# Turning and storing the result rows inside the last FFN turn

## The chip, the cores and the metric

The kernel runs on one core of one Trainium2 chip. The metric is the device time of one execution in microseconds. A core has TensorE (PE in the profile), VectorE (DVE), ScalarE (ACT), GpSimd (POOL) and SyncE (SP), which here only issues DMAs; they run side by side and wait for one another by semaphores.

## The reference

The input x is 4 batches of 1024 tokens of 128 channels in fp32. What is computed is a macaron block of three residual parts:

```
x = x + 0.5 * ffn(layernorm(x))       # f0
x = x + attention(layernorm(x))       # 16 heads, binarised weights
x = x + 0.5 * ffn(layernorm(x))       # f1, the same weights as f0

def ffn(x):                           # two layers
    for l in range(2):
        q, k, v = split(shift_token(x) @ wqkv[l])       # 8 heads of 64
        q, k = rotary(l2norm(q) * qs[l], l2norm(k) * ks[l])
        x = x + local_attention(q, k, v) @ wo[l]         # windows of 64 tokens, one back
        h = layernorm(shift_token(x)) * ln_g[l] + ln_b[l]
        a, g = split(h @ w1[l] + b1[l])                  # 341 hidden channels each
        x = x + (a * gelu(g)) @ w2[l] + b2[l]
    return x
```

shift_token takes half of the channels from the token before. The output has the shape of x, a row of 128 channels for each token.

## The kernel before

Activations are kept turned: channels on the 128 partitions, tokens along the free dimension. `m.X` [128, 4 x 1024] is the residual stream of the whole block, `m.xs` [128, 2, 4, 1025] the input of each of the two FFN layers, with one column of zeros ahead of each batch. Matrix multiplications accumulate in eight PSUM banks of 512 fp32 columns (`m.bank`).

The phases run one after the other, each a block with instruction streams for the five engines: setup, FFN f0, projections, attention, output, layer norm, FFN f1, store. Between phases `clear_semaphores` (L108) clears the phase's semaphores and puts a barrier over all engines.

`ffn_phase` (L372) goes over 16 tiles, eight tiles of 128 tokens (t) for each of two layers. One tile holds all four batches: tile t is the columns t x 128 to t x 128 + 127 of each batch. The work is software-pipelined by hand. `turns` (L463) calls `turn(n, f, x)` on each engine: n is the tile whose attention part runs, f the tile before it, whose FFN part (output projection to down projection) runs, x the tile after it, whose projections start. The order in each engine's turn is written out. The last call is `turn(None, tile(15), None)`: only the FFN part of the last tile is left, and nothing stands between its steps. In it the gated matmuls use separate bank pairs for each of the three chunks (`ag_banks(k, alone)`: banks 0 and 1, 2 and 3, 4 and 5), and the output projection, centring and down projection use bank 7, the variance bank 6. The head-wise part of the turn before it works in banks 2 to 5 (`pair(b)`: 2 and 3 for even batches, 4 and 5 for odd ones).

The steps of that last turn are, in the dependent order: `project_out` (PE, L559), `add_attention` (DVE, L872), `shift_tokens` (ACT, L724 and L725), `centre` (PE, L565), `square_centred` (ACT, L729), `variance` (PE, L572), `deviation` (ACT, L733 and L735), `scale_centred` (DVE, L877), `gated` for three chunks (PE, L580 and L582), `gelu` (ACT, L739), `gate` (DVE, L882), `project_down` (PE, L589), `add_gated` (DVE, L889 and L895). L889 writes the layer's output into the other half of `m.xs`; in the second layer L895 then adds half of it to `m.X`.

`store_phase` (L1611) turns `m.X` back into rows of tokens. Eight times TensorE turns four blocks of 128 x 128 into one bank (L1628), and VectorE copies the bank into `st_rows` (L1635). After every second copy SP issues one DMA of 512 KB, a batch (L1641), and it waits for all four at the end.

Of the kernel before, what the change touches and what calls it, by code (L numbers as in the profile page):

```python
# [100 lines left out]
def semaphore(nc, m, ctx, name):  # L101

    handle = ctx.enter_context(nc.semaphore(name))
    m.used_semaphores.append(handle)
    return handle
# [263 lines left out]
            last.then_inc(bias_mm, 1)  # L369


def ffn_phase(nc, m, name):  # L372
    ctx = ExitStack()
    with ctx:
        def sb(n, shape, dt=FP32):
# [45 lines left out]
         lv_ready, rstd_ready, hn_ready, w2_ready, out_done) = [sem(s) for s in per_it]  # L421
        a_ready, g_ready, gelu_done, u_ready = sem("a_ready"), sem("g_ready"), sem("gelu_done"), sem("u_ready")

        block = ctx.enter_context(nc.Block())

        qk_pair = m.psum[:, 0:2, :]

# [35 lines left out]
        def turns(engine, turn, before_layer=None):  # L463
            turn(None, None, tile(0))
            turn(tile(0), None, tile(1))
            for l in range(LAYERS):
                last = l == LAYERS - 1
                if before_layer is not None:
                    before_layer(l)
                with engine.Fori(0, NT - 2 if last else NT) as t:  # L470
                    def ahead(k):
                        it = t + (l * NT + k)
                        return Tile(l, t + k, it) if last else Tile(it // NT, it % NT, it)
                    turn(ahead(1), Tile(l, t, t + l * NT), ahead(2))
            turn(tile(LAYERS * NT - 1), tile(LAYERS * NT - 2), None)
            turn(None, tile(LAYERS * NT - 1), None)
# [4 lines left out]
        def _(pe):  # L481
# [103 lines left out]
            def project_down(f, alone=False):  # L585
# [4 lines left out]
                                            u[:, k, :], start=k == 0, stop=k == CH - 1)  # L590
                last.then_inc(w2_ready, 1)

            def turn(n, f, x):
                if n:
                    project_qk(n, 3)
                    turn_qk(n, 1)
                    turn_probs(n, 0)
                if f:
                    project_out(f)
                if n:  # L600
                    scores(n, 1)
                    outputs(n, 0)
                    project_v(n, 3)
                    turn_outputs(n, 0)
                if f:
                    centre(f)

                if x:
                    project_qk(x, 0)
                if n:  # L610
                    turn_qk(n, 2)
                    turn_probs(n, 1)
                if f:
                    variance(f, n)
                if n:
                    scores(n, 2)
                    outputs(n, 1)
                if x:
                    if f:
                        pe.wait_ge(lv_ready, f.now())  # L620
                    project_v(x, 0)
                if n:
                    turn_outputs(n, 1)
                if f:
                    if x:
                        pe.wait_ge(v_evicted, x.cur(0))
                    gated(f, 0, n is None)

                if x:
                    project_qk(x, 1)  # L630
                if n:
                    turn_qk(n, 3)
                    turn_probs(n, 2)
                if f:
                    gated(f, 1, n is None)
                if n:
                    scores(n, 3)
                    outputs(n, 2)
                if f:
                    gated(f, 2, n is None)  # L640
                if n:
                    turn_outputs(n, 2)

                if x:
                    project_qk(x, 2)
                    turn_qk(x, 0)
                if f:
                    project_down(f, n is None)
                if x:
                    project_v(x, 1)  # L650
                if n:
                    turn_probs(n, 3)
                if x:
                    scores(x, 0)
                if n:
                    outputs(n, 3)
                if x:
                    project_v(x, 2)
                if n:
                    turn_outputs(n, 3)  # L660
# [149 lines left out]
        def _(dve):  # L810
# [74 lines left out]
            def add_gated(f):  # L885
                x_out = m.xs[:, 1 - f.l, :, bass.ds(f.t * P + 1, P)]
                dve.wait_ge(x1_zero, 1)
                dve.wait_ge(w2_ready, f.now())
                nc.vector.scalar_tensor_tensor(x_out, G_BANK[:, :].rearrange("p (b t) -> p b t", b=B), m.b2_all[:, f.l:f.l + 1],  # L889
                                               x1[:, :, 1:P + 1], ALU.add, ALU.add).then_inc(out_done, 1)  # L890
                if f.l == LAYERS - 1:
                    x = m.X[:, :].rearrange("p (b t) -> p b t", b=B)[:, :, bass.ds(f.t * P, P)]
                    dve.wait_ge(x1_zero, 1)
                    dve.wait_ge(out_done, f.it + NT + 1)
                    nc.vector.scalar_tensor_tensor(x, x_out, 0.5, x, ALU.mult, ALU.add)  # L895

            def turn(n, f, x):
                if n:
                    rotate(n, 3)
                    sums(n, 3)  # L900
# [95 lines left out]
        def _(sp):  # L996
# [49 lines left out]
                    keep_values(x, 3)  # L1046

            turns(sp, turn)


def load_stacks(sp, scratch, Q, K, b, j, done):
# [556 lines left out]
                                               ALU.add, ALU.add).then_inc(added, 1)  # L1608


def store_phase(nc, m, a):  # L1611

    ctx = ExitStack()
    with ctx:  # L1614
        rows = ctx.enter_context(nc.sbuf_tensor("st_rows", [P, B * NT, C], FP32))
        back = semaphore(nc, m, ctx, "st_back")
        evicted = semaphore(nc, m, ctx, "st_evicted")
        stored = semaphore(nc, m, ctx, "st_stored")
        block = ctx.enter_context(nc.Block())
        N = B * NT // 4  # L1620

        @block.tensor
        def _(pe):
            for n in range(N):
                if n >= 4:
                    pe.wait_ge(evicted, n - 3)
                for i in range(4):
                    last = nc.tensor.transpose(m.bank[n % 4][:, i * P:(i + 1) * P], m.X[:, (4 * n + i) * P:(4 * n + i + 1) * P], m.ident[:, :])  # L1628
                last.then_inc(back, 1)

        @block.vector
        def _(dve):
            for n in range(N):
                dve.wait_ge(back, n + 1)
                nc.vector.tensor_copy(rows[:, 4 * n:4 * n + 4, :], m.bank[n % 4][:, :].rearrange("p (i c) -> p i c", i=4)).then_inc(evicted, 1)  # L1635

        @block.sync
        def _(sp):
            for b in range(B):
                sp.wait_ge(evicted, (b + 1) * NT // 4)  # L1640
                sp.dma_start(a["out"][b].rearrange("(t p) c -> p t c", p=P), rows[:, b * NT:(b + 1) * NT, :]).then_inc(stored, 16)  # L1641
            sp.wait_ge(stored, 16 * B)


def build(nc, a):
    ctx = ExitStack()
    with ctx:
# [48 lines left out]
            clear_semaphores(nc, m)  # L1696
        layernorm_phase(nc, m, "ln2", stream)
        clear_semaphores(nc, m)
        ffn_phase(nc, m, "f1")
        clear_semaphores(nc, m)  # L1700
        store_phase(nc, m, a)


def host_constants():
# [22 lines left out]
```

## Time and profile before

| | us |
|---|---|
| Three runs: lowest, median, highest | 2437.23, 2444.18, 2445.22 |
| The profiled execution, whole time | 2444.11 |
| Its span, from the first to the last instruction | 2441.1 |
| PE, DVE, ACT, POOL busy | 2267.7, 1802.2, 1502.4, 769.5 |
| Mean granted TensorE clock, of full speed | 0.969 |

Times of rows are microseconds from the start of the span. A row of the timeline gives start, busy time, engine, line, operation, what it writes and reads, and in brackets how long the engine had been idle and what released it. PEclk is the granted TensorE clock: 1.00 is 2.4 GHz and 0.50 is 1.2 GHz. The chain of waits follows the run back from its last instruction to what released each step.

### The profile page before, as it was taken

Reading aid. Unit: us, or ns where it says so; the run is one execution under the profiler, and the core shown is the slowest. Engines: PE = TensorE matmul, PEld = TensorE weight load, DVE = VectorE, ACT = ScalarE, POOL = GpSimd, SP = SyncE. Lnnn points to the kernel's source line nnn. Section 1 sums busy time; section 2 is a strip of 40 time slices with the busy share of each in tenths; the row PEclk is TensorE's granted clock in tenths of the full one; section 3 lists DMA queues with packets and bytes.
Section 4 is the critical chain, followed back from the end, with each engine's and each line's share of the span. In section 5 each row is a group of like instructions: output and inputs, shape, how many; then the busy total and the mean of one; then the engine's idle time right before and its main releaser. Section 6 shows DMA issues by size and latency. Waiting matters only on the chain. (4 is left out here: it accounts for less than half of the span.)

```text
span 2441.1 us, 49236 instructions
## 1 busy us (share of the span) xinstructions
PE 2267.7 (93%) x17324; PEld 1078.4 (44%) x17324; DVE 1802.2 (74%) x2550; ACT 1502.4 (62%) x1989; POOL 769.5 (32%) x692
## 2 busy tenths in 40 slices
PE   3899999999998879999999999997999999999996
PEld 2455555555555312222222222223555555555553
DVE  3677677677775489989989899925767777777773
ACT  2466666666665416767767677775666666666663
POOL 2534333343442350212112113004434434433430
PEclk9999999999999869999999999998999999999998
DMA  5221111111110160211211111002111111111111
GB/s 128 50 45 41 40 40 41 42 40 41 41 42 19 47 147 5 54 30 36 51 30 39 48 30 44 14 1 47 38 45 42 39 43 41 41 40 41 41 31 35
DMA packets 156681, 104.53 MB, mean 43 GB/s; under 512 B 105255, under 2 KB 132177, under 8 KB 154257
## 3 DMA queue, kind: packets, MB, share of 16 engines
q1 hardware_dynamic: 122000, 72.32, 12.6%
q0 software_dynamic: 32656, 29.30, 5.3%
q10 hardware_dynamic: 1904, 1.31, 0.2%
q8 instruction: 74, 1.21, 0.2%
q14 instruction: 47, 0.38, 0.1%
HBM read 34.68 MB, written 8.65 MB: 18 GB/s over the span
## 5 line engine op out<-in xcount | busy, mean ns | idle before, releaser
L1474 DVE TENSOR_REDUCE att_neg_half<-psum 128x1 f32<-128x512 f32 x1024 | 655.2, 685 | 32.2 <-PE psum L1375 30.1
L1449 ACT ACTIVATE att_probs<-psum 128x1024 f32<-128x1024 f32 x512 | 496.0, 1021 | 246.0 <-PE psum L1398 244.3
L956 POOL TENSOR_TENSOR f_rot<-f_rot 128x1024 f32<-128x1024 f32 x128 | 302.2, 2361 | 556.3 <-DVE f_rot L834 556.3
L829 DVE TENSOR_TENSOR f_rot<-psum,tab 128x1024 f32<-128x1024 f32 x128 | 156.8, 1225 | 270.9 <-ACT f_sq L676 201.1
L968 POOL TENSOR_TENSOR f_rot<-f_rot,f_rnorm 128x1024 f32<-128x1024 f32 x128 | 243.6, 1903 | 283.8 <-ACT f_rnorm L693 283.8
L1398 PE MATMUL psum<-Q,K 96*128 96x512 bf16 x1024 | 272.8, 389 | 11.3 <-issue 10.7
L492 PE MATMUL psum<-wqkv,f_hT 128*128 128x512 f32 (+1 forms) x512 | 252.1, 616 | 33.0 <-DMA f_hT<-xs 16.5
L1409 PE MATMUL psum<-att_probs,att_vq 128*9 128x512 f32 x2048 | 271.9, 603 | 0.6 <-ACT att_probs L1449 0.6
L1375 PE MATMUL psum<-Km,Qm 32*128 32x512 bf16 x704 | 167.4, 409 | 15.0 <-DVE psum L1506 13.1
L706 ACT ACTIVATE f_rot<-f_rot 128x1024 f32<-128x1024 f32 x128 | 135.3, 1057 | 70.5 <-DVE f_rot L849 69.8
L834 DVE TENSOR_TENSOR f_rot<-psum,tab 128x512 f32<-128x512 f32 x256 | 163.7, 681 | 0.0
L882 DVE SCALAR_TENSOR_TENSOR f_u<-psum,b_all,f_u 114x512 f32<-114x512 f32 x96 | 71.8, 748 | 122.0 <-ACT f_u L739 122.0
L849 DVE TENSOR_TENSOR f_rot<-psum,f_neg_max 128x1024 f32<-128x1024 f32 x128 | 156.8, 1225 | 4.3
L845 DVE TENSOR_REDUCE f_neg_max<-psum 128x8 f32<-128x1024 f32 x128 | 155.5, 1215 | 0.0
L840 DVE TENSOR_REDUCE f_ss<-f_sq 128x16 f32<-128x1024 f32 x128 | 154.7, 1209 | 0.0
L492 PEld LDWEIGHTS psum<-wqkv,f_hT 128*128 128x128 f32 x512 | 94.1, 195 | 136.4 <-issue 119.0
L507 PEld LDWEIGHTS psum<-ident,f_rot 128*128 128x128 f32 x1024 | 121.4, 143 | 69.1 <-issue 65.2
L543 PE MATMUL psum<-f_v_mix,f_probsT 128*64 128x65 f32 x2048 | 146.8, 224 | 2.2 <-ACT f_probsT L711 2.2
L739 ACT ACTIVATE f_u<-psum,b_all 114x512 f32<-114x512 f32 x96 | 66.0, 688 | 131.1 <-PE psum L582 130.8
L543 PE MATMUL psum<-f_v_cur,f_probsT 128*64 128x65 f32 x2048 | 146.7, 224 | 0.0
L1375 PEld LDWEIGHTS psum<-Km,Qm 32*128 32x128 bf16 x704 | 37.5, 91 | 246.1 <-DVE att_neg_half L1474 226.1
L1398 PEld LDWEIGHTS psum<-Q,K 96*128 96x128 bf16 x1024 | 81.7, 99 | 138.1 <-issue 52.8
(149 smaller groups left out, 3723.6 us busy)
## 6 DMA issues: line engine op xcount, KB each, us to landing
f_v_mix<-f_v_cur SPq DMA_DIRECT2D x256, 130.0 KB, 2.2
f_qkT<-f_qkT SPq DMA_DIRECT2D x128, 128.0 KB, 2.3
Q<-qk_parts POOLq DMA_DIRECT2D x16, 576.0 KB, 2.3
K<-qk_parts POOLq DMA_DIRECT2D x48, 192.0 KB, 8.7
f_hT<-xs SPq DMA_DIRECT2D x128, 64.0 KB, 2.1
qk_parts<-prj_parts SPq DMA_DIRECT2D x16, 256.0 KB, 4.7
Qm<-qk_parts POOLq DMA_DIRECT2D x40, 64.0 KB, 2.2
Km<-qk_parts POOLq DMA_DIRECT2D x80, 32.0 KB, 2.4
```

Of the source, the lines that this page charges most:

```text
L492: last = nc.tensor.matmul(qk_pair[:, i, :], hT[:, b, :], m.wqkv[:, bass.ds(n.l, 1), i * INNER:(i + 1) * INNER].rearrange("p a n -> p (a n) ...
L543: last = nc.tensor.matmul(pair(b)[WIN * w:WIN * (w + 1), h // 4, (h % 4) * (FD + 1):(h % 4 + 1) * (FD + 1)], probsT[b % 2][:, h, WIN * w:W ...
L829: nc.vector.tensor_tensor(rot[b][:, :].rearrange("p (q h d) -> p q h d", q=2, h=FH), qk, one, ALU.mult)
L834: last = nc.vector.tensor_tensor(dst[:, :, :, 32 * i:32 * i + 32], qk[:, :, :, 32 - 32 * i:64 - 32 * i], two[:, :, :, 32 * i:32 * i + 32], ...
L849: nc.vector.tensor_tensor(rot[b][:, :].rearrange("p (j a n) -> p a j n", j=PAIRS, a=2), pair(b).rearrange("p a (j n) -> p a j n", j=PAIRS) ...
L956: nc.gpsimd.tensor_tensor(rot[b][:, :], rot[b][:, :], rot2[b % 2][:, :], ALU.add).then_inc(add_done, 1)
L968: nc.gpsimd.tensor_tensor(qk, qk, rnorm[:, b, :].unsqueeze(2).broadcast_to([P, 2 * FH, FD]), ALU.mult).then_inc(k_ready, 1)
L1375: last = nc.tensor.matmul(bank[:, :], Qm[q.slot(ahead)][rows, qt * P:(qt + 1) * P], Km[q.slot(ahead)][rows, kc * 512:(kc + 1) * 512], star ...
L1398: last = nc.tensor.matmul(e_slot(e)[:, h % 2, :], K[q.slot()][:, h, kt * P:(kt + 1) * P], Q[q.slot()][:, h, qc * 512:(qc + 1) * 512], star ...
L1409: last = nc.tensor.matmul(O[32 * h:32 * h + DH + 1, :], vq[q.slot(ahead)][:, kt, h, :], probs[u % 2][:, h, :], start=kt == 0, stop=kt == N ...
L1449: nc.scalar.activation(probs[u % 2][:, 2 * e:2 * e + 2, :], e_slot(e), ACT.Exp, scale=float(DH) ** -0.5).then_inc(e_done, 1)
L1474: last = nc.vector.tensor_reduce(neg_half[:, q.slot(ahead), row, kc:kc + 1], bank[:, :], AX.X, ALU.max, negate=True)
```

## The change

`ffn_phase` gets an argument `out`, given for f1 only. There the last turn is another function on TensorE and VectorE, `last_turn`. TensorE turns the tiles 0 to 6 of `m.X` back into rows between its own steps, four blocks (one for each batch) into one of the banks 2 to 5 (`turn_back`), and VectorE copies each bank to `rows` (`keep_rows`), which is the half of `m.xs` that held the input of the second layer. SP waits for seven copies and then issues four DMAs, one for each batch, of 896 tokens each. The last tile is turned and copied after `x_done`, a semaphore that the last L895 raises, and stored by one DMA of 256 KB. TensorE waits for the seven copies ahead of the second gated chunk, whose banks they free. The store phase and the clearing and barrier ahead of it are gone.

```diff
@@ -369,7 +369,7 @@
             last.then_inc(bias_mm, 1)
 
 
-def ffn_phase(nc, m, name):
+def ffn_phase(nc, m, name, out=None):
     ctx = ExitStack()
     with ctx:
         def sb(n, shape, dt=FP32):
@@ -421,7 +421,17 @@
          lv_ready, rstd_ready, hn_ready, w2_ready, out_done) = [sem(s) for s in per_it]
         a_ready, g_ready, gelu_done, u_ready = sem("a_ready"), sem("g_ready"), sem("gelu_done"), sem("u_ready")
 
+
+
+        early = NT - 1
+        rows = m.xs[:, LAYERS - 1, :, 1:T + 1].rearrange("p b (t c) -> p b t c", t=NT)
+        turned_back, rows_ready, x_done, stored = (
+            sem(i) for i in ("turned_back", "rows_ready", "x_done", "stored"))
+
         block = ctx.enter_context(nc.Block())
+
+        def row_bank(t):
+            return m.bank[2 + t % 4]
 
         qk_pair = m.psum[:, 0:2, :]
 
@@ -590,7 +600,38 @@
                                             u[:, k, :], start=k == 0, stop=k == CH - 1)
                 last.then_inc(w2_ready, 1)
 
+            def turn_back(t):
+                if t >= 4:
+                    pe.wait_ge(rows_ready, t - 3)
+                for b in range(B):
+                    last = nc.tensor.transpose(row_bank(t)[:, b * P:(b + 1) * P], m.X[:, (b * NT + t) * P:(b * NT + t + 1) * P], m.ident[:, :])
+                last.then_inc(turned_back, 1)
+
+            def last_turn(f):
+                pe.wait_ge(ot_evicted, f.cur(B - 2))
+                pe.wait_ge(out_done, f.it + NT)
+                turn_back(0)
+                turn_back(1)
+                project_out(f)
+                turn_back(2)
+                turn_back(3)
+                centre(f)
+                turn_back(4)
+                variance(f, None)
+                turn_back(5)
+                turn_back(6)
+                gated(f, 0, True)
+                pe.wait_ge(rows_ready, early)
+                gated(f, 1, True)
+                gated(f, 2, True)
+                project_down(f, True)
+                pe.wait_ge(x_done, 1)
+                turn_back(NT - 1)
+
             def turn(n, f, x):
+                if out is not None and n is None and x is None:
+                    last_turn(f)
+                    return
                 if n:
                     project_qk(n, 3)
                     turn_qk(n, 1)
@@ -892,9 +933,33 @@
                     x = m.X[:, :].rearrange("p (b t) -> p b t", b=B)[:, :, bass.ds(f.t * P, P)]
                     dve.wait_ge(x1_zero, 1)
                     dve.wait_ge(out_done, f.it + NT + 1)
-                    nc.vector.scalar_tensor_tensor(x, x_out, 0.5, x, ALU.mult, ALU.add)
+                    last = nc.vector.scalar_tensor_tensor(x, x_out, 0.5, x, ALU.mult, ALU.add)
+                    if isinstance(f.t, int) and f.t == NT - 1:
+                        last.then_inc(x_done, 1)
+
+            def keep_rows(t):
+                dve.wait_ge(turned_back, t + 1)
+                nc.vector.tensor_copy(rows[:, :, t, :], row_bank(t).rearrange("p (b c) -> p b c", b=B)).then_inc(rows_ready, 1)
+
+            def last_turn(f):
+                keep_rows(0)
+                keep_rows(1)
+                add_attention(f)
+                keep_rows(2)
+                keep_rows(3)
+                keep_rows(4)
+                keep_rows(5)
+                scale_centred(f)
+                keep_rows(6)
+                for k in range(CH):
+                    gate(f, k, True)
+                add_gated(f)
+                keep_rows(NT - 1)
 
             def turn(n, f, x):
+                if out is not None and n is None and x is None:
+                    last_turn(f)
+                    return
                 if n:
                     rotate(n, 3)
                     sums(n, 3)
@@ -1046,6 +1111,13 @@
                     keep_values(x, 3)
 
             turns(sp, turn)
+            if out is not None:
+                sp.wait_ge(rows_ready, early)
+                for b in range(B):
+                    sp.dma_start(out[b, 0:early * P, :].rearrange("(t p) c -> p t c", p=P), rows[:, b, 0:early, :]).then_inc(stored, 16)
+                sp.wait_ge(rows_ready, NT)
+                sp.dma_start(out[:, early * P:, :].rearrange("b p c -> p b c"), rows[:, :, early, :]).then_inc(stored, 16)
+                sp.wait_ge(stored, 16 * (B + 1))
 
 
 def load_stacks(sp, scratch, Q, K, b, j, done):
@@ -1608,40 +1680,6 @@
                                                ALU.add, ALU.add).then_inc(added, 1)
 
 
-def store_phase(nc, m, a):
...
 def build(nc, a):
     ctx = ExitStack()
     with ctx:
@@ -1696,9 +1734,7 @@
             clear_semaphores(nc, m)
         layernorm_phase(nc, m, "ln2", stream)
         clear_semaphores(nc, m)
-        ffn_phase(nc, m, "f1")
-        clear_semaphores(nc, m)
-        store_phase(nc, m, a)
+        ffn_phase(nc, m, "f1", a["out"])
 
 
 def host_constants():
```

## Rows read from the trace of the kernel before

**Rows 1.** The chain of waits that ended last: start us, us, what.
```profile
2434.79 0.60 DVE st_rows L1635
```

**Rows 2.** Instructions in order of time, the end: start us, us, engine line [idle before].
```profile
2427.47 0.75 DVE L889 SCALAR_TENSOR_TENSOR xs<-psum,b_all,f_x 128x512 f32<-128x512 f32 x1 [1.29 <-PE psum L589]
2428.34 0.69 DVE L895 SCALAR_TENSOR_TENSOR X<-xs,X 128x512 f32<-128x512 f32 x1
2429.85 3.86 PE L1628 MATMUL psum<-ident,X 128*128 128x128 f32 x32 [2.48 <-PEq L118]
2430.51 4.88 DVE L1635 COPY st_rows<-psum 128x512 f32<-128x512 f32 x8 [1.48 <-PE psum L1628]
2431.83 4.22 SPq L1641 DMA_DIRECT2D out<-st_rows  x4
```

**Rows 3.** Waits of SP's queue, last 17 us: waiter <- awaited: us in total, times, longest.
```profile
SPq L1614 <- DMA out<-st_rows: 4.6, 1, 4.6
```

**Rows 4.** Stretches of the last turn and the store phase: busy us, PEclk, DMA share, GB/s.
```profile
2404.00:2407.00 3.00, 3.00 (x5) 1.35 (x4) 0.00 (x0) 0.28 (x1) 0.00 (x0) 0.50 0.00 0
2408.00:2410.00 2.00, 0.43 (x2) 0.00 (x0) 0.69 (x1) 0.72 (x2) 0.00 (x0) 1.00 0.00 0
2411.00:2420.00 9.00, 6.15 (x7) 1.59 (x6) 0.69 (x1) 3.20 (x4) 0.00 (x0) 0.50 0.00 0
2422.00:2427.00 5.00, 5.00 (x13) 1.82 (x11) 2.25 (x3) 1.38 (x2) 0.00 (x0) 1.00 0.00 0
2429.85:2433.71 3.86, 3.86 (x32) 3.41 (x32) 3.20 (x6) 0.00 (x0) 0.00 (x0) 1.00 0.24 68
2434.00:2438.00 4.00, 0.00 (x0) 0.00 (x0) 1.39 (x3) 0.00 (x0) 0.00 (x0) 1.00 1.00 282
```

**Rows 5.** Instructions in order of time, the last turn of f1.
```profile
2401.70 0.66 PE L552 MATMUL psum<-ident,f_o 128*128 128x128 f32 x4 [1.04 <-DVE f_o L860]
2403.04 5.40 PE L559 MATMUL psum<-f_oT,w_all 128*128 128x512 f32 x8 [0.69 <-ACT f_oT L717]
...
2410.59 1.92 PE L565 MATMUL psum<-f_h,centre 128*128 128x512 f32 x2 [2.15 <-ACT f_h L725]
...
2413.20 2.07 PE L572 MATMUL psum<-f_hn,mean_ones 128*128 128x512 f32 x2 [0.69 <-ACT f_hn L729]
...
2416.69 0.69 DVE L877 TENSOR_TENSOR f_hn<-psum,f_hn 128x512 f32<-128x512 f32 x1 [7.46 <-ACT f_hn L735]
2417.44 2.05 PE L580 MATMUL psum<-f_hn,w_all 128*114 128x512 f32 x2 [2.17 <-DVE f_hn L877]
...
2421.21 0.69 ACT L739 ACTIVATE f_u<-psum,b_all 114x512 f32<-114x512 f32 x1 [3.25 <-PE psum L582]
```

**Rows 6.** The same operations in an ordinary turn before it.
```profile
2363.51 3.60 PE L559 MATMUL psum<-f_oT,w_all 128*128 128x512 f32 x8
...
2371.19 1.02 PE L565 MATMUL psum<-f_h,centre 128*128 128x512 f32 x2
...
2386.07 1.11 PE L580 MATMUL psum<-f_hn,w_all 128*114 128x512 f32 x2 [1.78 <-DVE f_u L882]
...
2388.08 0.69 ACT L739 ACTIVATE f_u<-psum,b_all 114x512 f32<-114x512 f32 x1 [1.11 <-PE psum L582]
```

**Rows 7.** One stretch of the last turn of f0, columns as in rows 4.
```profile
797.00:799.00 2.00, 1.31 (x3) 0.50 (x2) 0.00 (x0) 1.59 (x2) 0.00 (x0) 0.50 0.00 0
```

**Rows 8.** DMA issues over the whole span: count, KB each, median us to landing.
```profile
K<-qk_parts POOLq DMA_DIRECT2D x48, 192.0 KB, 8.7
...
out<-st_rows SPq DMA_DIRECT2D x4, 512.0 KB, 4.3
...
att_w<-binary_weights SPq DMA_DIRECT2D x1, 256.0 KB, 2.4
```

**Rows 9.** The store line's four DMAs: duration, first and last start; to landing.
```profile
L1641 SPq DMA_DIRECT2D out<-st_rows x4: 372/400/637, 2431.8 to 2435.4; - x4
...
DMA to landing us min/median/max: 3.3/4.3/5.2
```

More of the change, by code:

```diff
@@ L1608, in _ @@
                                                ALU.add, ALU.add).then_inc(added, 1)
-def store_phase(nc, m, a):
[L1613 to L1642, printed above, removed]
 def build(nc, a):
```

## The prediction

> **What bounds the kernel now.** I read the chain of waits first, because it says what ends the run. It reports the store phase alone: the last piece is the copy of turned rows on VectorE at 2434.79 [rows 1]. Behind it there is only the wait of SP's queue for the four output DMAs, 4.6 us [rows 3]. The timeline then shows what stands ahead: the last write of X (L895) ends at 2428.34 + 0.69 = 2429.03, and the first transpose of the store phase starts 0.8 us later, after the barrier [rows 2]. From 2429.03 to the end of the span, 2441.1, are 12.0 us in which nothing is computed that the result needs beyond 32 transposes and eight copies. The DMA engines bound the larger part of it: in 2434 to 2438 their share is 1.00 at 282 GB/s with no matmul running [rows 4]. The four DMAs are 512 KB each [rows 8], issued between 2431.8 and 2435.4 and landing 3.3 to 5.2 us after issue [rows 9].
>
> The third thing to see is the clock in the last FFN turn. While TensorE waits for ScalarE and VectorE there, the granted clock is 0.50 (1.2 GHz) in 2404 to 2407, back at 1.00 in 2408 to 2410, 0.50 again from 2411 to 2420, then 1.00 [rows 4]. The turn is one dependent chain, so each slow matmul in it is on the path.
>
> **The tail.** The change takes away the clearing of semaphores, the barrier, the 32 transposes in a row, the eight copies in a row and the four full-size DMAs. Left behind the last X write are one step each: four transposes, one copy, one 256 KB DMA.
> - Wake-up of PE 0.1, four transposes with their latency 0.66 (L552, the same shape [rows 5]).
> - A VectorE pass over 512 elements of a partition 0.69 (as L895, which also writes strided tiles of 128 [rows 2]), hand-offs 0.05.
> - The DMA. The first store of 512 KB landed after 3.3 us [rows 9]; at 282 GB/s its bytes take 1.9, so 1.4 is fixed; 256 KB then take 0.9 + 1.4 = 2.3. A load of 256 KB took 2.4 [rows 8]. I take 2.4; the bounds are 2.3 and, if it shares the engines with others as the last store did, 5.2 [rows 9]; the farthest row for a DMA of this size is 8.7 for 192 KB [rows 8].
> - From landing to the end of the span 0.5 (2435.4 + 5.2 = 2440.6 against 2441.1 [rows 9]).
>
> Sum 4.4 against 12.0: **7.6 us less**.
>
> **The early stores.** They wait for seven copies. The seventh stands right behind L877 on VectorE, which ends at 2417.4 in the old timeline [rows 5]. So 7/8 of 2.1 MB, 1.8 MB, leave from there on, 6.5 us at 282 GB/s [rows 4]. With the faster turn below they run from about 2415 to 2422 and the last store goes out at about 2425. Nothing else uses SP's queue: it has no step in a turn without a following tile, nor has POOL. If the rate were half, the last store would wait some 4 us.
>
> **The added work in the turn.** 28 transposes at 3.86/32 = 0.12 us [rows 4] and seven copies of 0.69, step by step:
> - Rows 0 and 1 (8 transposes, 0.97) go between the last turning of outputs, which ends issuing about 2402.2, and the output projection at 2403.04 [rows 5]. The 0.8 us gap does not hold them with hand-over: 0.2 late. Bounds: 0, and 1.2 at the slow clock.
> - Rows 2 and 3 (0.97) lie in the wait for x1 and the shifted copies, which is 2410.59 - 2408.44 = 2.15 us. Nothing.
> - Row 4 (0.5) lies in the 0.69 wait for the square [rows 5]. Nothing.
> - Rows 5 and 6 (0.97) lie between variance and the first gated matmul, 2.17 us [rows 5]. The copy of row 5 is queued ahead of L877 on VectorE: ready 0.7 after the variance, done 1.4 after it, when ScalarE's two passes are done too (2416.69 - 2415.27 = 1.42 [rows 5]). Nothing at the full clock, 0.4 at the slow one. The seventh copy is ahead of the first gate and hides under the gated matmuls and the table load; PE's wait for it stands ahead of the second gated pair, done some 0.7 us after L877 when the first pair takes 2.
> Sum: **0.2 more**.
>
> **The clock.** This is the term with the widest bounds. The clock fell after TensorE had done only the output matmuls, four transposes and the first projection matmuls between two gaps; these gaps now hold 0.97 us of transposes each. Do transposes keep the clock up? In the store phase nothing but transposes ran, and the clock stayed at 1.00 through them and in 2434 to 2438 behind them [rows 4]. So I take it that it stays at 2.4 GHz through the turn. An ordinary turn gives the prices: projection 3.60 against 5.40, two matmuls alone about 1.11 against 1.92 (centre) and 2.07 (variance), and from the first gated matmul to the first gelu 2388.08 - 2386.07 = 2.01 against 2421.21 - 2417.44 = 3.77 [rows 5, 6]. That is 1.80 + 0.81 + 0.96 + 1.76 = **5.3 less**. Bounds: 5.3 less, and 9.5 more if the clock stays down all the way (worked out below).
>
> **Total.** 7.6 + 5.3 - 0.2 = 12.7 us. The profiled execution took 2444.11 (span 2441.1 and 3.0 around it), as the median of the runs, 2444.18: 2444.1 - 12.7 = **2431.4**.
>
> **Rivals.**
> - *The clock falls a little earlier.* In the last turn of f0, the same code, it was at 0.50 already in 797 to 799, where the projection starts [rows 7]; the added transposes come too late to prevent that. Then the eight transposes cost 1.0 more and part of the projection is slow before the dense work brings the clock back: 0.5 (at most 1.8 and the rest of the 1.2 above). 2431.4 + 1.5 = 2432.9. For it: one of the two last turns in this trace. Against: nothing; it changes little.
> - *The clock goes as before*, because the gaps left are still long enough. Then only the tail counts: 7.6 less, 0.2 and 0.4 more, 2444.1 - 7.0 = 2437.1. For it: centre alone, then 0.69 of waiting, was followed by 0.50. Against: each gap is now about half as long.
> - *The clock stays down from the first added transpose to the end* (the slower side). Place: the whole last turn. Price at half speed, by 0.43 more for a matmul of 512 columns (3.60/8 = 0.45 at full speed [rows 6]): rows 0 and 1, 1.2; projection 8 x 0.85 = 6.8 against 5.4, 1.4; row 5 ahead of L877, 0.4; second and third gated pairs, eight matmuls, 3.4; the down projection, whose first four matmuls (3.4) no longer hide under gelu, gate and hand-offs (0.69 as L739, 0.75 as L889 [rows 2, 5], and 0.16), 1.8, and its last two, 0.85; the last four transposes, 0.45. Together 9.5, less 7.6: 1.9 more, 2446.0. It is slower as soon as the slow clock adds over 7.6, which takes all of the turn. Against it is the store phase's clock, and that 2417 to 2420 of dense gated work brought it back before.
> - *The last store is late*, because the early ones are slower than 282 GB/s or because a read from xs, one element off a tile's start, is. 5.2 to 8.7 in place of 2.4: 2434.2 to 2437.7.
>
> The Trainium skill (TensorE: Matmul & The Clock Gate, Part 4: PE-mode transpose) says that transposes do not count as busy time of TensorE in the way that matmuls do and that the full clock does not engage for them. That speaks for the second and third rivals, 2437.1 and 2446.0; the trace as far as it goes contradicts it, with 3.86 us of transposes alone at a granted clock of 1.00 [rows 4].
>
> **How the numbers follow.** Chances: the forecast 0.50, earlier fall 0.22, clock as before 0.12, late store 0.07, clock down throughout 0.04, anything else 0.05. The three runs of before lie between 2437.2 and 2445.2, so an execution can differ by some us for other reasons. The range goes from 2426 (5 below the forecast for that spread) to 2438, which takes in the clock as before. 0.3%, 7.3 us, is about what a measurement of this kernel can tell from none: faster is below 2436.8. That takes in the forecast, the earlier fall, most of the late store, and not quite half of the second rival: 0.85. Same 0.12, slower 0.03.
>
> **What would show it.** Right: the added transposes at 0.12 apart around the projection; a projection of 3.6 us, centre and variance of 1.0 to 1.1; PEclk 1.00 (or one slow stretch early) in the last turn; the last X write near 2424 of the span; four early DMAs issued near 2415 and landed before the last is issued; span end 4.4 us behind the last X write. Wrong: a PEclk of 0.50 in the gated matmuls, a projection starting over 0.5 us behind the last output eviction, VectorE's L877 waiting for a row copy, a last DMA that lands more than 3.3 us after issue, or a stretch ahead of the last turn that has changed by more than 1 us.

## The result and the profile after

The change makes the kernel faster: 2428.71 us median of seven runs (2426.44 to 2437.32) against 2444.17 (2437.23 to 2448.99, seven runs). The ratio is 0.9947, 95% interval 0.993 to 0.9965, or 13.0 us (8.6 to 17.1); the two medians lie 15.5 apart. The forecast was 2431.4, 12.7 less than before, and 2.7 above the median measured. The profiled execution took 2426.44 with a span of 2424.1, 17.0 under the span of before; the two more runs of the changed kernel further down had medians of 2428.76 and 2428.93.

The timeline of the changed kernel, from the last turning of outputs on (start us, us, engine line, in brackets the idle time before it). L562 is the old L552, L569 the projection, L575 centre, L582 variance, L590 the gated matmuls, L936 the last write of X, L607 the new transposes, L942 the copies, L1117 and L1119 the stores. The rows of weight loads are left out:

```profile
2397.83 0.66 PE L562 MATMUL psum<-ident,f_o 128*128 128x128 f32 x4 [1.04 <-DVE f_o L901]
2398.32 1.04 PE L607 MATMUL psum<-ident,X 128*128 128x128 f32 x8
...
2399.20 3.68 PE L569 MATMUL psum<-f_oT,w_all 128*128 128x512 f32 x8
...
2402.71 1.04 PE L607 MATMUL psum<-ident,X 128*128 128x128 f32 x8
...
2405.03 1.13 PE L575 MATMUL psum<-f_h,centre 128*128 128x512 f32 x2 [1.28 <-ACT f_h L766]
...
2406.85 1.12 PE L582 MATMUL psum<-f_hn,mean_ones 128*128 128x512 f32 x2 [0.25 <-ACT f_hn L770]
...
2407.81 1.04 PE L607 MATMUL psum<-ident,X 128*128 128x128 f32 x8
...
2408.45 0.69 DVE L942 COPY xs<-psum 128x512 f32<-128x512 f32 x1 [1.12 <-PE psum L607]
...
2409.39 0.69 DVE L918 TENSOR_TENSOR f_hn<-psum,f_hn 128x512 f32<-128x512 f32 x1 [0.25 <-ACT f_hn L776]
2410.00 0.68 DVE L942 COPY xs<-psum 128x512 f32<-128x512 f32 x1
2410.14 1.11 PE L590 MATMUL psum<-f_hn,w_all 128*114 128x512 f32 x2 [1.29 <-DVE f_hn L918]
2410.71 3.66 SPq L1117 DMA_DIRECT2D out<-xs  x4
...
2412.15 0.69 ACT L780 ACTIVATE f_u<-psum,b_all 114x512 f32<-114x512 f32 x1 [1.49 <-PE psum L592]
```

This answers [rows 5]. The added transposes fill part of every gap of TensorE, and the steps are near the prices of the ordinary turn [rows 6]: projection 3.68 (5.40 before), centre 1.13 (1.92), variance 1.12 (2.07), first gated matmul to first gelu 2412.15 - 2410.14 = 2.01 (3.77). The end:

```profile
2419.27 0.69 DVE L936 SCALAR_TENSOR_TENSOR X<-xs,X 128x512 f32<-128x512 f32 x1
2420.02 0.65 PE L607 MATMUL psum<-ident,X 128*128 128x128 f32 x4 [1.72 <-DVE X L936]
2420.71 0.69 DVE L942 COPY xs<-psum 128x512 f32<-128x512 f32 x1 [0.75 <-PE psum L607]
2421.43 0.38 SPq L1119 DMA_DIRECT2D out<-xs  x1
```

X is written at 2419.96, the copy is done at 2421.40, and the store of 256 KB is the last thing. SP's waits (us in total, times, longest), as [rows 3]:

```profile
SPq L374 <- DMA out<-xs: 1.9, 1, 1.9
```

The stores (first the four early ones, then the last), as [rows 9]:

```profile
L1117 SPq DMA_DIRECT2D out<-xs x4: 420/859/1392, 2410.7 to 2413.0; - x4
...
DMA to landing us min/median/max: 3.1/4.8/5.7
```

```profile
L1119 SPq DMA_DIRECT2D out<-xs x1: 380/380/380, 2421.4 to 2421.4; - x1
...
DMA to landing us min/median/max: 2.3/2.3/2.3
```

And the whole of the last turn, from the last reciprocal to the end of the write of X (columns as in [rows 4]):

```profile
2396.84:2419.96 23.12, 17.65 (x62) 8.81 (x62) 10.52 (x17) 8.40 (x11) 0.00 (x0) 1.00 0.28 79
```

PEclk is 1.00 over all of it. From here on "the turn" is this stretch, which can be found in every kernel: 2400.71 to 2429.03 before, 28.3 us; 23.1 now. "The tail" is from there to the end of the span: 12.0 us before, 4.1 now. Together 13.1 of the 17.0 us. The other 3.9 lie ahead of the last turn, which starts at 2396.84 in place of 2400.71, where the code has not changed.

### The profile page after: what moved, and what is told of

Same layout as the page of the kernel before. It is cut to its first block and busy times, and to the rows that moved or that the text cites. A ratio compares the mean times of both kernels' runs of the same rounds, so it can differ in the third digit from the quotient of the medians.

```text
span 2424.1 us, 49214 instructions
## 1 busy us (share of the span) xinstructions
PE 2260.1 (93%) x17324; PEld 1076.9 (44%) x17324; DVE 1802.5 (74%) x2550; ACT 1502.0 (62%) x1989; POOL 768.5 (32%) x692
## 5 line engine op out<-in xcount | busy, mean ns | idle before, releaser
L1546 DVE TENSOR_REDUCE att_neg_half<-psum 128x1 f32<-128x512 f32 x1024 | 655.1, 684 | 30.1 <-PE psum L1447 28.1
L502 PE MATMUL psum<-wqkv,f_hT 128*128 128x512 f32 (+1 forms) x512 | 251.4, 614 | 32.6 <-DMA f_hT<-xs 16.5
L1470 PE MATMUL psum<-Q,K 96*128 96x512 bf16 x1024 | 271.4, 387 | 11.1 <-issue 10.5
L509 PE MATMUL psum<-wqkv,f_hT 128*128 128x512 f32 (+1 forms) x256 | 142.6, 639 | 0.0
```

Source lines behind the costliest of these rows:

```text
L502: last = nc.tensor.matmul(qk_pair[:, i, :], hT[:, b, :], m.wqkv[:, bass.ds(n.l, 1), i * INNER:(i + 1) * INNER].rearrange("p a n -> p (a n) ...
L1470: last = nc.tensor.matmul(e_slot(e)[:, h % 2, :], K[q.slot()][:, h, kt * P:(kt + 1) * P], Q[q.slot()][:, h, qc * 512:(qc + 1) * 512], star ...
L1546: last = nc.vector.tensor_reduce(neg_half[:, q.slot(ahead), row, kc:kc + 1], bank[:, :], AX.X, ALU.max, negate=True)
```

## The experiments

Each kernel ran beside the kernel before on the same chip: e1 to e4 on one, e5 to e8 on a second, e9 to e12 on a third. For each the profile tells the turn and the tail; its ratio to the kernel before carries the rest.

**e1: the transposes alone.** The kernel before, with its store phase, and this in f1's last turn:

```diff
+            def turn_idle(t):
+                for b in range(B):
+                    nc.tensor.transpose(m.bank[2 + t % 4][:, b * P:(b + 1) * P], m.X[:, (b * NT + t) * P:(b * NT + t + 1) * P], m.ident[:, :])
+
+            def last_turn(f):
+                pe.wait_ge(ot_evicted, f.cur(B - 2))
+                pe.wait_ge(out_done, f.it + NT)
+                turn_idle(0)
+                turn_idle(1)
+                project_out(f)
+                turn_idle(2)
+                turn_idle(3)
+                centre(f)
+                turn_idle(4)
+                variance(f, None)
+                turn_idle(5)
+                turn_idle(6)
+                gated(f, 0, True)
...
```

Nobody reads what these transposes write.

> The kernel before with its store phase kept, and the 28 transposes of tiles 0 to 6 added in the gaps of f1's last turn on TensorE alone, into banks that nobody reads. Theory (transposes in the gaps keep the granted clock at 2.4 GHz): PEclk 1.00 through the last turn; from the start of the last output turning (L552) to the end of the last X write 22.1 us in place of 27.3 (2429.03 - 2401.70), as in the changed kernel (2419.96 - 2397.83 = 22.1); the store phase still 12.0; the time some 5 us under the kernel before (ratio 0.998). Rival A (the turn got shorter by something else in the change, not by the transposes on TensorE): 27.3 stays, ratio 1.000. Rival B (transposes don't count for the clock): clock 0.50 in the projection and the gated matmuls, 27.3 plus 0.2 to 1.5, ratio 1.0 to 1.001.

Measured: ratio 0.9989 (0.9975 to 1.0004), an interval that takes in no gain at all, so that the timeline has to decide. The turn took 24.7 us, 2404.89 to 2429.60. VectorE's reciprocal and write of X, and three stretches of the turn:

```profile
2404.89 0.21 DVE L882 RECIPROCAL f_rden<-psum 128x8 f32<-128x8 f32 x1 [1.53 <-PE psum L543]
...
2428.91 0.69 DVE L920 SCALAR_TENSOR_TENSOR X<-xs,X 128x512 f32<-128x512 f32 x1
```

```profile
2404.89:2406.00 1.11, 0.12 (x1) 0.12 (x2) 0.97 (x3) 0.00 (x0) 0.00 (x0) 1.00 0.00 0
2406.04:2409.45 3.41, 3.41 (x14) 2.89 (x14) 0.00 (x0) 1.88 (x2) 0.00 (x0) 0.50 0.00 0
2409.45:2429.60 20.15, 15.66 (x49) 7.12 (x48) 5.08 (x7) 6.52 (x9) 0.00 (x0) 1.00 0.00 0
```

The clock fell once, for 3.4 us, just ahead of the first added transposes, and then stayed at 1.00 through centre, variance and the gated matmuls. Without a copy or a DMA, the transposes made the turn 3.6 us shorter than the 28.3 of the kernel before. Rivals A and B both fall by this turn. The size expected (5.2) was missed by the early fall, 1.6.

The tail was 12.8. In it the clock fell to 0.50 shortly before the store phase and came back while TensorE did nothing but the 32 transposes, which run from 2430.42 to 2435.52:

```profile
2430.42:2433.20 2.78, 2.78 (x13) 2.78 (x14) 1.38 (x2) 0.00 (x0) 0.00 (x0) 0.50 0.02 6
2433.40:2435.50 2.10, 2.10 (x20) 1.88 (x18) 2.10 (x4) 0.00 (x0) 0.00 (x0) 1.00 0.67 185
```

So here transposes alone were followed by the full clock.

**e2: the tail alone.** The changed kernel; tiles 0 to 6 are neither turned nor copied, the waits for them are gone, and what is stored for them is xs as it lies. The early stores wait for `scale_centred` in place of the seven copies.

```diff
-                turn_back(0)
-                turn_back(1)
                 project_out(f)
-                turn_back(2)
-                turn_back(3)
...
-                sp.wait_ge(rows_ready, early)
+                sp.wait_ge(hn_ready, LAYERS * NT + 1)
```

> The changed kernel without the transposes and copies of tiles 0 to 6: their rows in the output are what lies in xs, unturned; the four early DMAs and the path of the last tile are kept. Theory: the clock falls to 0.50 in the last turn as in the kernel before, so 27.3 us from the last output turning to the end of the last X write, and 4.1 from there to the end: 31.4, against 39.4 before and 26.3 changed; ratio near 0.997. Rival (the tail is worth it all, the clock is chance): 22.1 + 4.1 = 26.3, PEclk 1.00 in the turn, ratio 0.9947 as the change. Bound: if the clock falls at another place, 29 to 33.

Measured: ratio 0.9966 (0.9954 to 0.9978). The turn took 2398.02 to 2426.34 = 28.3, the tail 4.2:

```profile
2398.02 0.21 DVE L886 RECIPROCAL f_rden<-psum 128x8 f32<-128x8 f32 x1 [1.53 <-PE psum L553]
...
2425.65 0.69 DVE L924 SCALAR_TENSOR_TENSOR X<-xs,X 128x512 f32<-128x512 f32 x1
```

```profile
2401.30:2404.60 3.30, 3.30 (x5) 1.35 (x4) 0.00 (x0) 0.30 (x1) 0.00 (x0) 0.50 0.00 0
2404.70:2408.00 3.30, 1.15 (x4) 0.29 (x2) 0.69 (x1) 1.26 (x2) 0.00 (x0) 1.00 0.00 0
2408.10:2418.30 10.20, 7.35 (x8) 2.06 (x8) 0.69 (x1) 3.20 (x4) 0.00 (x0) 0.50 0.24 70
```

The same two falls as before, slow at the projection and from centre to the gated matmuls. With everything of the change but the transposes and copies in the gaps, the turn is as long as before. e1 and e2 together split the gain: the tail 7.9 us, the clock the rest. The ratios agree within their intervals: e2's is worth 8.3 us (5.4 to 11.2) and e1's 2.7 (-1.0 to 6.1), against 13.0 for the whole.

**e3: no early stores.** The changed kernel, with

```diff
-                sp.wait_ge(rows_ready, early)
+                sp.wait_ge(rows_ready, NT)
                 for b in range(B):
-                    sp.dma_start(out[b, 0:early * P, :].rearrange("(t p) c -> p t c", p=P), rows[:, b, 0:early, :]).then_inc(stored, 16)
-                sp.wait_ge(rows_ready, NT)
-                sp.dma_start(out[:, early * P:, :].rearrange("b p c -> p b c"), rows[:, :, early, :]).then_inc(stored, 16)
-                sp.wait_ge(stored, 16 * (B + 1))
+                    sp.dma_start(out[b].rearrange("(t p) c -> p t c", p=P), rows[:, b, :, :]).then_inc(stored, 16)
+                sp.wait_ge(stored, 16 * B)
```

> The changed kernel with all stores issued behind the last copy: four DMAs of 512 KB, no early ones; all transposes as in the change. Theory (the DMA engines bound the tail): from the last X write to the end 4.1 + 1.75 MB more at 285 GB/s, 6.4 = 10.5 us; ratio 0.9973. Rival (the fixed cost of a DMA bounds it, the bytes are cheap): three more issues of 0.4, 5.3 us, ratio 0.9952. Barrier and transposes in a row then account for 12.0 - 10.5 = 1.5 us of the store phase.

Measured: ratio 0.9977 (0.9967 to 0.9988). The end in the timeline and what SP waited for:

```profile
2428.38 0.69 DVE L936 SCALAR_TENSOR_TENSOR X<-xs,X 128x512 f32<-128x512 f32 x1
...
2429.13 1.01 PE L607 MATMUL psum<-ident,X 128*128 128x128 f32 x4 [1.72 <-DVE X L936]
2430.18 0.69 DVE L942 COPY xs<-psum 128x512 f32<-128x512 f32 x1 [1.10 <-PE psum L607]
2430.90 4.02 SPq L1117 DMA_DIRECT2D out<-xs  x4
```

```profile
SPq L374 <- DMA out<-xs: 4.8, 1, 4.8
```

The write of X ended at 2429.07 and the span at 2440.1: 11.0 us against the 10.5 expected, the transposes taking 1.01 in place of 0.65 at the slow clock. Less these 0.36 us, e3's tail is 6.5 us longer than that of the change. So of the tail's 7.9 us, 6.5 are bytes that had to wait for the last tile, and some 1.4 the barrier and the phase's own transposes and copies. The turn had one early fall and took 24.7.

**e4 and e7: the same transposes in f0.** The changed kernel with turn_idle, as in e1, in f0's last turn. Run twice.

> The changed kernel with 28 transposes into unread banks added in the gaps of f0's last turn too. Theory: f0's last turn goes at 2.4 GHz: from its last output turning to its last L889-line write about 5.4 us shorter (824.8 - 796.24 = 28.6 before, some 22.1 expected), the whole 5 to 6 us under the changed kernel, ratio to before 0.992 to 0.993. Rival (what keeps the clock is the copies or DMAs of f1, or transposes only help by chance of place): f0's turn unchanged or longer by up to 1.5 us, ratio 0.9947 to 0.9953. An early fall of the clock, ahead of the first added transpose, would leave about 1.5 of the 6.

> The changed kernel with 28 unread transposes in f0's last turn as well, once more. In its first profile f0's last turn took 23.1 us in place of 28.3 to 29.6, but its ratio was that of the change, 0.9946 (0.993 to 0.9963), from six runs. Theory: the 5 us are real and the ratio with more runs is 0.9925 to 0.9935, below that of the change run beside it. Rival (the gain is given back later, in the projection or attention phase, by a clock that falls there in its place): ratio equal to the change run beside it, with f0's turn short and the span from the start of the projections to the end longer by 4 to 5 us than in the change.

Measured: ratios 0.9946 (0.993 to 0.9963) and 0.9951 (0.9935 to 0.9967). f0's turn took 23.1 us in both, without a fall; in e7:

```profile
794.14:817.26 23.12, 17.64 (x62) 8.81 (x62) 6.05 (x10) 8.40 (x11) 0.00 (x0) 1.00 0.00 1
```

In the same execution f1's turn fell early and took 24.6 (2397.20 to 2421.80), as in e4 (24.7):

```profile
2398.10:2401.40 3.30, 3.21 (x13) 2.95 (x14) 1.08 (x3) 1.88 (x2) 0.00 (x0) 0.50 0.00 0
2401.50:2421.80 20.30, 15.82 (x50) 7.22 (x48) 8.56 (x14) 6.52 (x9) 0.00 (x0) 1.00 0.32 91
```

The mechanism is shown once more, 5 us of it, and the expected gain of the whole did not come: the ratios are within 0.0003 of those of the change (0.9947, and 0.9954 beside e7). The stretch behind f0, from the start of the projections to the end, shows where it went. For e7 and the changed kernel:

```profile
817.50:2426.40 1608.90, 1521.54 (x10864) 641.04 (x10864) 1256.04 (x1880) 1022.46 (x1291) 464.23 (x473) 0.96 0.18 42
```

```profile
824.60:2424.10 1599.50, 1514.10 (x10864) 638.22 (x10864) 1256.08 (x1880) 1022.46 (x1291) 463.31 (x473) 0.97 0.18 42
```

1608.9 against 1599.5. In six profiles of kernels with f0 bare or filled in part (the changed kernel three times, e5, and e9 and e10 below) this stretch is 1599.2 to 1606.2 us, mean 1602.6; in the four with f0 filled (e4, e7, e8, e11) 1606.7 to 1609.0, mean 1608.2. So the rival's account fits better: what f0 gained was missing behind it. Part of that is in f1: its phase and the tail took 772.4 in e7 and 772.8 in e4, against 768.1 in the changed kernel, and 2 us of this are the early fall and the slower tail of these two. That the shorter f0 is the cause isn't shown. From the end of f0 to the last reciprocal of f1, where the code is that of the kernel before but for e8's and e11's twelve transposes, the four with f0 filled took 1579.7 to 1581.3 us (mean 1580.2) and the ten others 1572.2 to 1581.5 (mean 1576.5), so it may be chance.

**e5: a bare wait ahead of the projection.**

```diff
-                turn_back(0)
-                turn_back(1)
                 project_out(f)
+                turn_back(0)
+                turn_back(1)
                 turn_back(2)
```

On VectorE their two copies moved behind `add_attention` too.

> The changed kernel with the transposes of tiles 0 and 1 moved behind the output projection, so that the wait ahead of it is bare again and the four later places are filled. So far a last turn of f1 or f0, from the reciprocal of its last outputs to the end of the last X write, took 28.3 or 29.6 us bare with two falls of the clock (3.4 or 6.8 us at the projection, 10.2 us from centre on), 23.1 filled without a fall, and 24.7 filled with one early fall of 3.4. Theory (each fall belongs to the wait just ahead of it): the first fall comes back in every run, the second stays away: 24.7 to 25.7 us, PEclk 1.00 from centre on, ratio 0.995. Rival (the transposes work by their sum over the turn): no fall or both, 23.1 or 28.3.

Measured: ratio 0.9957 (0.9942 to 0.9972), and in the turn

```profile
2403.03:2426.31 23.28, 17.80 (x62) 8.81 (x62) 10.42 (x17) 8.40 (x11) 0.00 (x0) 1.00 0.27 79
```

23.3 us, no fall. The theory was wrong: a bare wait ahead of the projection does not bring the first fall in every run. One profile can't say whether it makes it likelier.

**e6 and e12: the change again.**

> The changed kernel as it is, for its spread and as the neighbour of the other three on this chip. Theory (the early fall depends on where the last turn happens to lie): the last turn takes 23.1 or 24.7 us, tail 4.1 or 4.6, ratio 0.9947 within 0.001. Rival (the first profile was a lucky one in the turn itself, the clock falls as before in others): 28.3 in the turn, ratio 0.997.

> The changed kernel as it is, beside the version above on the same chip. Theory: ratio 0.995, f1's turn 23.1 or 24.7 us, f0's 25.3 to 29.6. Rival (f1's turn has a second fall in some executions too): 26 us or more in f1's turn.

Measured: ratios 0.9954 (0.9935 to 0.9972) and 0.9944 (0.9932 to 0.9957); both turns 23.1 us at PEclk 1.00, tails 4.3 and 4.1. f0's turn, the same code as before the change, took 26.6 and 28.3. The gain in the turn is not the luck of one profile.

**e9 and e10: which wait brings the long fall.** The changed kernel, with unread transposes in f0's last turn at some places only: e9 turn_idle(2) and (3) behind project_out, e10 turn_idle(4) behind centre, (5) and (6) behind variance.

> The changed kernel with eight unread transposes in f0's last turn at one place only, behind the output projection, in the wait of some 2.2 us for x1 and its shifted copies. In all nine last turns without transposes the clock was at 0.50 for 6.8 to 10.2 us from 8.5 to 11.5 us after the last reciprocal, which is where centre stands; in none of the ten filled ones. Theory (that fall comes from the wait behind the projection, the longest without work): it stays away, PEclk 1.00 from centre on, f0's turn 23.2 to 25.5 us (with or without the early fall). Rival (the shorter waits around centre and variance count as much): the fall comes, later by one step or at the same place, 25.5 to 28 us.

> The changed kernel with twelve unread transposes in f0's last turn behind centre (4) and variance (8) only; the waits ahead of and behind the projection are bare. Theory (the long fall comes from the wait behind the projection): the fall comes still, but the denser work behind it ends it sooner, 25 to 28.3 us in f0's turn. Rival (the waits around centre and variance make the fall): it stays away, 23.1 to 24.8 us.

Measured: ratios 0.9949 (0.9934 to 0.9965) and 0.995 (0.9934 to 0.9967). f0's turn in e9, 26.0 us, and in e10, 27.3 us:

```profile
798.20:805.00 6.80, 5.58 (x10) 2.63 (x11) 0.35 (x2) 1.88 (x2) 0.00 (x0) 0.50 0.00 0
805.10:823.52 18.42, 12.62 (x34) 4.90 (x32) 5.08 (x7) 6.51 (x9) 0.00 (x0) 1.00 0.00 0
```

```profile
797.20:803.90 6.70, 5.71 (x10) 2.76 (x11) 0.12 (x2) 1.88 (x2) 0.00 (x0) 0.50 0.00 0
804.00:807.30 3.30, 1.29 (x3) 0.22 (x2) 0.69 (x1) 1.17 (x2) 0.00 (x0) 1.00 0.00 0
807.40:810.80 3.40, 3.35 (x7) 1.89 (x8) 0.00 (x0) 0.60 (x1) 0.00 (x0) 0.50 0.00 0
810.90:823.60 12.70, 9.75 (x28) 4.05 (x26) 4.38 (x6) 4.66 (x6) 0.00 (x0) 1.00 0.01 2
```

Both had a long early fall, 6.8 us. In e9, with the wait behind the projection filled, the clock did not fall again; in e10, with that wait bare, it fell again behind it, for 3.4 us in place of 10.2. The three bare turns with the same long early fall (f0 of the kernel before, e1 and e5) all fell again, for some 10.2 us. So, by one profile each, transposes in the wait for x1 and its shifted copies keep the second fall away, and those further on shorten it. By its length alone, 26.0 us, e9 lies in the rival's range and half a microsecond beyond the theory's, through the long early fall; it is the clock behind 805.1 that speaks for the theory.

**e8 and e11: the two waits ahead of the last turn filled as well.** The kernel of e4 with six unread transposes ahead of the last outputs and six ahead of their turning, in the turn before the last one. `turn_unread` is six transposes into bank 0:

```diff
+                if n and x is None:
+                    pe.wait_ge(rot_done, n.cur(3))
+                    turn_unread(n)
                 if n:
                     outputs(n, 3)
...
+                if n and x is None:
+                    turn_unread(n)
                 if n:
                     turn_outputs(n, 3)
```

> As the kernel with unread transposes in f0's last turn, and with six more (0.72 us) in each of the two waits of 1.1 us ahead of the last outputs and of their turning, in the turn before the last one, in f0 and f1. Theory (the early fall of 3.4 us comes from these two bare waits): no fall within the last turn in either phase, 23.1 us each, up to 0.2 more for the added transposes; ratio 0.992. Rival (the early fall has another cause, or transposes are too thin there): a last turn of 24.7 in one of the two phases, ratio as without them; and if the added transposes delay the chain, 24 without any fall.

> The kernel with unread transposes in f0's last turn and in the two waits of 1.1 us ahead of the last turn of f0 and f1, once more, beside the change as it is. Theory (both last turns are now free of falls wherever they lie): 23.1 us each, ratio 0.992 to 0.994 and 4 to 6 us (0.002) below the change beside it. Rival (what it gains goes under in the clock's falls in the attention phase, whose length varied from 750 to 757 us from profile to profile): 23.1 us each, but ratio within 0.0005 of the change.

Measured: ratios 0.9941 (0.9922 to 0.9959) and 0.9925 (0.9913 to 0.9937). The turns of f0 and f1 in e11:

```profile
795.41:818.53 23.12, 18.41 (x68) 9.32 (x68) 6.05 (x10) 8.40 (x11) 0.00 (x0) 1.00 0.00 1
2398.23:2421.35 23.12, 18.40 (x68) 9.33 (x68) 10.52 (x17) 8.40 (x11) 0.00 (x0) 1.00 0.28 80
```

23.1 us in both phases, in e8 too, with no fall in any of the four turns. The added transposes cost nothing there: from the last but one reciprocal to the last it is 10.1 us, as in the changed kernel. That they keep the early fall away isn't shown: 9 of the other 24 last turns had it, and at that rate four turns without one come by chance about once in seven. The twelve runs of this version lie at 2421.3 to 2430.8, median 2425.3, and its medians on the two chips, 2426.45 and 2424.69, are the lowest; the change beside them had 2428.76 and 2428.93. The ratio of e11 lies 0.0019 (4.6 us) below that of the change on the same chip, where the intervals overlap by 0.0005; in the pair before it was 0.0013, with intervals that overlap widely. A gain of some 3 to 5 us over the change is likely and not shown. The two turns save 5.6 on average (28.0 to 23.1 in f0, and the early fall of f1).

## Why the prediction came out as it did

| Step | Predicted | Measured |
|---|---|---|
| Tail after the last write of X | 4.4 | 4.1, in other profiles to 4.6 |
| of it the last store, issue to landing | 2.4 | 2.3 |
| Tail's gain | 7.6 | 7.9 |
| Early stores | done before the last is issued | issued from 2410.7, last issued at 2413.0, landed within 5.7 |
| Delay of the projection by rows 0 and 1 | 0.2 | 2399.20 - 2397.83 = 1.37 against 1.34: 0.0 |
| Clock, no fall | 5.3 | 5.2 in this turn |
| Early fall | +1.5, chance 0.22 | +1.5 to +1.6, in 4 of 9 turns |
| Stretches ahead of the last turn | unchanged | 3.9 us shorter, so X is written at 2420.0 and not near 2424, and the early stores start at 2410.7 and not near 2415 |

*The tail* went as worked out, by the fixed part and the rate of the old stores: the 256 KB took 2.3. The last early store was issued at 2413.0 and landed by 2418.7, so the last one, at 2421.43, found the DMA engines free.

*The hiding places* held. The copy of row 5 started at 2408.45 and ended 0.25 us before L918 (the old L877) could start at 2409.39. The copy of row 6 ran beside the first gated pair.

*The clock* is the term that the forecast rested on, and the assumption behind it, that transposes keep it up, is what e1 shows by itself. What stood for it in the trace of before was thin: in the store phase the clock was at 1.00 through the transposes, but also in 2434 to 2438, where TensorE did nothing [rows 4]. The evidence came with e1, where the clock rose during the transposes. Ten last turns without transposes in the gaps (f1: before, e2; f0: before, the changed kernel, e1, e2, e3, e5, e6, e12) took 25.4 to 29.6 us, mean 28.1, each with a slow stretch of 6.8 to 10.2 us from centre on (in e3 from variance on). Nine turns of f1 with the transposes (the changed kernel three times, e1, e3, e4, e7, e9, e10) took 23.1 in five cases and 24.6 to 24.7 in four, mean 23.8, none with that stretch. With that the rivals of an unchanged clock (2437.1) and of a slow one throughout (2446.0) fall. One reading behind the first of them was wrong: it has the clock at 0.50 after centre and the wait of 0.69, but PEclk is 0.50 from 2411 on, while centre runs (2410.59 to 2412.51 [rows 4, 5]); the long wait is the one ahead of it, of 2.15 us, which e9 and e10 point to as well. The Trainium skill (TensorE: Matmul & The Clock Gate, Part 4: PE-mode transpose) has it that the full clock does not engage for transposes. These runs contradict it, with 23.1 us at 1.00 in the changed kernel and the rise from 0.50 to 1.00 in e1's store phase.

*The chance of the early fall was mis-sized.* It was given 0.22 and came in four of nine turns. Its price in the turn was right, 1.5 to 1.6. The prediction left out that it moves the tail as well: the clock falls once more in the tail, and in e3, e4 and e7 that fall caught the last four transposes, which took 1.01 to 1.10 us in place of 0.65 (0.79 in e6). The clock gives 28.1 - 23.8 = 4.3 us on average in the turn, in place of 5.3 - 0.22 x 1.5 = 5.0. The added transposes did not prevent the early fall, which comes 0.8 to 1.2 us behind the last reciprocal, ahead of the first of them (1.5 behind it); with the two waits ahead of them filled too it was absent in four turns of four, which may be chance.

*What the sum of the profile missed* is the 3.9 us ahead of the last turn, which the prediction named as a sign of being wrong. Nothing there was changed, and it is no gain of the change. 1.25 us of it are f0's last turn (29.6 before, 28.3 now), and 2.3 the attention phase, which is the same code with the same busy VectorE. Before, in the changed kernel, and in e8:

```profile
877.50:1629.60 752.10, 733.44 (x4256) 180.99 (x4256) 680.54 (x1172) 512.02 (x544) 140.03 (x244) 0.95 0.16 37
```

```profile
876.00:1625.80 749.80, 731.45 (x4256) 180.73 (x4256) 680.36 (x1172) 512.04 (x544) 139.42 (x244) 0.96 0.17 37
```

```profile
870.20:1627.20 757.00, 738.05 (x4256) 181.00 (x4256) 680.60 (x1172) 512.04 (x544) 139.49 (x244) 0.95 0.17 37
```

From 749.8 to 757.0 us, with DVE at 680.4 to 680.6 while PE's busy time moves from 731 to 738, which fits slower matmuls. e6, the changed kernel again, took 752.7, so it moves from execution to execution of one kernel too. Part of the spread of some 10 us between runs of one kernel will come from there. By the ratio of the runs, which averages over it, the change is worth 13.0 us (8.6 to 17.1), against 12.2 for an average turn (4.3) and the tail (7.9). The mechanism was forecast rightly; that 12.7 and 13.0 lie so close is in part luck, with an interval this wide.

## What to carry to other kernels

A separate store phase at the end costs its bytes: store what is final as soon as it is final, and leave one tile, one pass of each engine and the smallest DMA behind the last write. In a dependent chain with short TensorE steps look at the granted clock before counting its waits as free: here transposes moved into the waits, 0.5 to 1 us for each wait, gave back 3.6 to 5.2 us of a turn beside the work that they hid. Judge such a gain by the stretch it is made in, and the whole by ratios of many runs, because the stretches elsewhere, unchanged, moved the total by as much here.

## What the hardware showed that was not expected

In every one of the ten last turns without transposes PEclk went to 0.50 for 6.8 to 10.2 us during centre or variance, the first steps behind a wait of some 2.2 us. With eight transposes (1.04 us) in that wait alone it stayed at 1.00 in e9, and without them it fell for 3.4 us in e10, by one profile each.

In e1's store phase PEclk rose from 0.50 to 1.00 with nothing but transposes on TensorE for 2.9 us before.

The four early stores took SP 0.42 to 1.39 us each to issue, and in e3, from the same tensor and one behind the other, 0.42 to 1.54:

```profile
L1117 SPq DMA_DIRECT2D out<-xs x4: 419/964/1543, 2430.9 to 2433.4; - x4
...
DMA to landing us min/median/max: 3.3/5.4/6.4
```

The old ones from st_rows took 0.37 to 0.64 [rows 9]. The old ones had the copies between them; whether the tensor or the missing pause makes the difference wasn't tried. It cost nothing in the change.
